# Graph layer with 8 experts: degrees counted by place in each group's 20 destinations, weight sums beside the node loop

### Which function is being tuned?

```python
deg = segment_sum(ones, col, N); dinv = where(deg > 0, rsqrt(deg), 0)
norm = dinv[row] * dinv[col]
xw = layernorm(x) @ gcn_W
z = tanh(segment_sum(xw[row] * norm[:, None], col, N) + gcn_b)
g = sigmoid(z @ gate_W + gate_b); xl = layernorm(x) @ lin_W + lin_b
x = x + batchnorm(relu((1 - g) * xl + g * z))
# then the experts, on layernorm(x):
xe = layernorm(xt)[None] * ln_g[:, None] + ln_b[:, None]
h = gelu(einsum('end,edh->enh', xe, W1) + b1); y = einsum('enh,ehd->end', h, W2) + b2
out = x + top-2 softmax-weighted sum of y
```

### What was edited?

- Degrees: for each tile, VectorE makes 20 masks of "destination minus the group's smallest equals w" (`near`). TensorE multiplies each of 20 x 4 strided quarters of them by a column of ones: 80 products count, for each group, the edges at each of its 20 places. A group's counts lie on 104 partitions in 40 columns; masks of the 40 counted nodes' low and high parts (`cell_lo`, `cell_hi`), the high one multiplied by the counts, give the histogram in 40 products.
- Weight sums: eight 1 MB slots in place of four, in halves. Three of W1 are summed ahead of the node loop; the other five of W1 and two of W2 in the node loop, two half sums in three steps; six of W2 in the first six chunks.
- The edge indices, the number of passes and W1's scales are made in the node loop's steps (`beside`); W2's scale in chunks 6 and 7.
- A second pass, which runs only where a group spans more than 20 destinations, counts the degrees again in the old way (left out below, as are most of the buffers' places).

```diff
+        near = WALL[:, NEAR0:NEAR0 + ET * WINDOW].rearrange("p (w t) -> p w t", w=WINDOW)
+        m0 = NEAR0 + ET * WINDOW
+        cell_lo = WALL[:, m0:m0 + NEAR * LOW].rearrange("p (t k) -> p t k", k=LOW)
+        cell_hi = WALL[:, m0 + NEAR * LOW:m0 + NEAR * (LOW + HIGH)].rearrange("p (t k) -> p t k", k=HIGH)
...
-        SLOTS = [S[:]] + [B[:, i * KD * H:(i + 1) * KD * H] for i in range(3)]
+        SLOTS = [WALL[:, 2 * i * KD * H:2 * (i + 1) * KD * H].bitcast(F32) for i in range(E)]
+        W2_ORDER = [h * E // 2 + e for e in range(E // 2) for h in range(2)]
...
-                raw = SLOTS[n % 4]
-                if n < E:
-                    sp.dma_start(raw.rearrange("p (k h) -> p k h", k=KD),
-                                 W1[n:n + 1, :, :].rearrange("a (k p) h -> p (a k) h", p=P)).then_inc(s_ring[n % 4], 16)
-                else:
-                    sp.dma_start(raw.rearrange("p (c d) -> p c d", c=KH), w2[n - E]).then_inc(s_ring[n % 4], 16)
-
-            for a in range(0, NT, 5):
-                sp.wait_ge(s_tlo, a + 5)
-                sp.dma_start(t_dram[a * P:(a + 5) * P, :].rearrange("(t p) d -> p t d", p=P), TT[:, a:a + 5, :]
-                             ).then_inc(s_t_st, 16)
+            for n in range(E):
+                sp.dma_start(SLOTS[n].rearrange("p (k h) -> p k h", k=KD),
+                             W1[n:n + 1, :, :].rearrange("a (k p) h -> p (a k) h", p=P)).then_inc(s_ring[n], 16)
...
-                last.then_inc(s_abs, 1)
-
-            act.wait_ge(s_mean, 1)
-            act.activation(nst[:, 3, :], nst[:, 2, :], ACT.Sqrt, bias=epst, scale=1.0 / D).then_inc(s_sq, 1)
+            def sums(n, k):
+
+                e, second = n % E, n >= E
+                if k == 0:
+                    act.wait_ge(s_ring[e], 32 if second else 16)
+                half = SLOTS[e][:, k * H:(k + 1) * H]
+                at = E * KD + e * KD + k if second else n * KD + k
+                last = act.activation(half, half, ACT.Abs, accum_out=asum[:, at:at + 1])
+                if k == 1:
+                    last.then_inc(s_abs, 1)
+            for n in range(3):
+                for k in range(KD):
+                    sums(n, k)
 
...
+                n = 3 + (s - 1) // 3
+                if s % 3 and n < E + 2:
+                    sums(n if n < E else E + W2_ORDER[n - E], s % 3 - 1)
...
+                    if not second and u < E - 2 and j in (5, 10):
+                        sums(E + W2_ORDER[2 + u], (j - 5) // 5)
+                    if second and isinstance(u, int) and u == E and j == 0:
+                        act.wait_ge(s_w_sc, 2)
+                    if not second and u == 0 and j == 0:
+                        act.wait_ge(s_w_sc, 1)
                     if j in (3, 8):
...
             for c in range(2):
                 last = pe.matmul(Q[2][:, c * ROWS:(c + 1) * ROWS], tmin_w[0:ROWS, c * P:(c + 1) * P],
                                  ident[0:ROWS, 0:ROWS], start=True, stop=True)
             last.then_inc(s_tmin_bc, 1)
+
+            pe.wait_ge(s_par, 16 * 8)
+            pe.transpose(PB[:, 0:PROWS], prow[0:PROWS, :], ident[0:PROWS, 0:PROWS]).then_inc(s_par_T, 1)
+
+            pe.wait_ge(s_near, 1)
+            for w in range(WINDOW):
...
+            pe.wait_ge(s_tmin, 3)
             pe.transpose(PB[0:1, SPAN0:SPAN0 + ROWS], tspan[0:ROWS, :], ident[0:ROWS, 0:ROWS]).then_inc(s_span_T, 1)
+            pe.wait_ge(s_gmax, 1)
+            pe.transpose(PA[0][0:1, 128:256], wam, ident[:]).then_inc(s_gmax_pe, 1)
+            pe.wait_ge(s_gmax, 2)
+            pe.matmul(PA[0][:, 256:257], ones[0:1, :], wamr[0:1, :], start=True, stop=True).then_inc(s_gmax_pe, 1)
 
             pe.wait_ge(s_masks, 1)
-            for t in range(ET):
-                mm = pe.matmul(Q[3][0:LOW, 0:HIGH], mask_lo[:, :, t], mask_hi[:, :, t], start=(t == 0), stop=(t == ET - 1))
-                if t == ET * 7 // 16:
-                    pe.wait_ge(s_gmax, 1)
...
-            link(dve.tensor_copy(lo16, lohi_i))
-            link(dve.tensor_scalar(lohi_i, dst_i, LOW.bit_length() - 1, None, ALU.arith_shift_right))
-            link(dve.tensor_copy(hi16, lohi_i))
-            dve.sem_inc(s_edges_done, 1)
-
+            dve.tensor_copy(tiles_of(dst_f), rows4(Q[0]))
+            dve.wait_ge(s_tmin_bc, 1)
+            link(dve.tensor_copy(gmin[:, 0:NG].rearrange("p (q c) -> p q c", c=2),
+                                 Q[2][:, 0:NG].rearrange("p (c q) -> p q c", c=2)))
+            link(dve.tensor_tensor(dst_rel[:].rearrange("p (g a) -> p g a", a=PAIR), dst_f.rearrange("p (g a) -> p g a", a=PAIR),
+                                   gmin[:, 0:NG].rearrange("p (g a) -> p g a", a=1).to_broadcast([P, NG, PAIR]), ALU.subtract))
+            link(dve.tensor_copy(rel16, dst_rel[:]))
+            for w in range(WINDOW):
+                last = dve.tensor_scalar(near[:, w, :], rel16, float(w), None, ALU.is_equal)
+            last.then_inc(s_near, 1)
...
             link(dve.tensor_copy(params[:], PB[:, 0:PROWS]))
             dve.tensor_scalar(halfb, params[:, CV + 2 * KD:CV + 3 * KD], 0.5, None, ALU.mult).then_inc(s_params, 1)
 
-            for j in range(LOW):
-                dve.tensor_scalar(mask_lo[:, j, :], lo16, float(j), None, ALU.is_equal)
-
...
-                                  ALU.mult).then_inc(s_tmin, 1)
+            link(dve.tensor_tensor(node.rearrange("r (c w) -> r c w", c=2), iota_c[0:ROWS, 0:WINDOW].rearrange("r (a w) -> r a w", a=1).to_broadcast([ROWS, 2, WINDOW]),
+                                   tmin[0:ROWS, :].rearrange("r (c a) -> r c a", a=1).to_broadcast([ROWS, 2, WINDOW]), ALU.add))
+            link(dve.tensor_copy(node_i, node))
+            link(dve.tensor_scalar(part_i, node_i, LOW - 1, None, ALU.bitwise_and))
+            dve.tensor_copy(node_lo, part_i)
+            link(dve.tensor_scalar(node_i, node_i, LOW.bit_length() - 1, None, ALU.arith_shift_right))
+            link(dve.tensor_copy(node_hi, node_i))
+
+            def spread(v, n):
+                return v.rearrange("p (t a) -> p t a", a=1).to_broadcast([ROWS, NEAR, n])
+
+            def steps_of(n):
+                return iota_c[0:ROWS, 0:n].rearrange("p (a n) -> p a n", a=1).to_broadcast([ROWS, NEAR, n])
+            dve.tensor_tensor(cell_lo[0:ROWS], spread(node_lo, LOW), steps_of(LOW), ALU.is_equal)
+            dve.tensor_tensor(cell_hi[0:ROWS], spread(node_hi, HIGH), steps_of(HIGH), ALU.is_equal)
+            dve.wait_ge(s_gcnw, 16)
+            dve.tensor_reduce(wam, gcnF, AX, ALU.max, apply_absolute_value=True).then_inc(s_gmax, 1)
+            dve.wait_ge(s_srcs, 48)
+            dve.tensor_copy(edge_sf[0:ROWS, :], edge_s[0:ROWS, :]).then_inc(s_edge_f, 1)
...
             dve.tensor_reduce(tspan[0:ROWS, :], tdif[0:ROWS, :], AX, ALU.max).then_inc(s_tmin, 1)
-
-            for j in range(HIGH):
-                last = dve.tensor_scalar(mask_hi[:, j, :], hi16, float(j), None, ALU.is_equal)
-            last.then_inc(s_masks, 1)
...
-            link(dve.tensor_reduce(npass_f, PB[0:1, SPAN0:SPAN0 + ROWS], AX, ALU.max))
-            link(dve.tensor_scalar(npass_f, npass_f, float((1 << 16) // WINDOW + 1), None, ALU.mult))
...
-                last = dve.bn_stats(svx[:, t, :], XIN[:, t, :])
-            link(last)
-            combine(svx).then_inc(s_mean, 1)
-            dve.wait_ge(s_gcnw, 16)
-            dve.tensor_reduce(wam, gcnF, AX, ALU.max, apply_absolute_value=True).then_inc(s_gmax, 1)
+            def row_stats(t0, t1):
+                for t in range(t0, t1):
+                    if t % XG == 0:
+                        dve.wait_ge(s_x[t // XG] if t < 4 * XG else s_xlast, 16)
+                    last = dve.bn_stats(svx[:, t, :], XIN[:, t, :])
+                return last
+            row_stats(0, 2 * XG)
+            dve.wait_ge(s_cells, 1)
+            link(dve.tensor_copy(cell16, PA[1][0:ROWS, 0:NEAR]))
+            dve.tensor_tensor(cell_hi[0:ROWS], cell_hi[0:ROWS], spread(cell16, HIGH), ALU.mult).then_inc(s_masks, 1)
             dve.wait_ge(s_gmax_pe, 1)
             dve.tensor_reduce(wamr[0:1, :], PA[0][0:1, 128:256], AX, ALU.max).then_inc(s_gmax, 1)
...
+
+            link(row_stats(2 * XG, NT))
+            combine(svx).then_inc(s_mean, 1)
...
+            def beside(s):
+
+                if s == 3:
+                    dve.wait_ge(s_edge_T, 2)
+                    link(dve.tensor_copy(tiles_of(src_i), rows4(PX)))
+                if s == 4:
+                    dve.tensor_copy(src_g.rearrange("p (u r) -> p u r", u=CHUNKS),
+                                    src_i.rearrange("p (u r) -> p u r", u=CHUNKS)[:, :, DENSE * PAIR:])
+                    link(dve.tensor_scalar(srcl_i, src_i, P - 1, None, ALU.bitwise_and))
+                if s == 5:
+                    dve.tensor_copy(src_lo[:], srcl_i)
+                if s == 6:
+                    link(dve.tensor_scalar(src_i, src_i, P.bit_length() - 1, None, ALU.arith_shift_right))
+                if s == 7:
```

(189 more changed lines are left out.)

200 lines of the change are left out of this document (119 added, 81 removed).

### What did one profiled run look like?

The page is one execution under the profiler, slowest core; times in us unless marked ns, Lnnn a source line. Parts: engine busy times, 40 slices in busy tenths (PEclk is TensorE's granted clock), DMA queues, the critical chain, the costliest instruction groups (busy, mean ns, idle before and its releaser), DMA issues.

```text
span 889.1 us, 20367 instructions
## 1 busy us (share of the span) xinstructions
PE 728.2 (82%) x6801; PEld 595.0 (67%) x6802; DVE 538.8 (61%) x1577; ACT 392.6 (44%) x730; POOL 333.3 (37%) x381
## 2 busy tenths in 40 slices
PE   0599989999999999684785129999999999999910
PEld 0598746666678888541385118999999899998810
DVE  6923787777778787378956934444444444444347
ACT  0772544444445555367744004444444444445500
POOL 1000027666667777342000561344334433343110
PEclk9999999999999999877555559999999999999965
DMA  8980235545457777691251000111111111111057
GB/s 283 386 278 1 90 131 153 167 140 152 159 172 245 230 236 229 230 332 50 86 193 59 0 24 25 49 49 47 47 48 52 47 47 52 48 48 44 20 191 266
DMA packets 60831, 113.44 MB, mean 128 GB/s; under 512 B 6835, under 2 KB 39895, under 8 KB 60378
## 3 DMA queue, kind: packets, MB, share of 16 engines
q1 hardware_dynamic: 47542, 76.82, 25.5%
q0 software_dynamic: 13056, 35.67, 12.7%
q10 hardware_dynamic: 164, 0.05, 0.0%
HBM read 87.02 MB, written 25.50 MB: 127 GB/s over the span
## 4 chain that ended last, share of the span: by engine, by line
PE 70%; DVE 15%; DMA 4%; POOL 4%; ACT 3%; issue 3%; SPq 0%; DVEq 0%; POOLq 0%; ACTq 0%
PE ph L1059 17%; PE ph L924 12%; PE pa L1076 8%; PE ph L1076 8%; PE pa L896 6%; PE ph L837 5%; PE pb L946 3%; POOL R L574 2%; PE px L956 2%; PE pa L870 2%; PE pb L1012 2%; DMA A<-expert_rows 2%; PE px L1044 2%; DVE WALL L1154 1%; PE ph L908 1%
## 5 line engine op out<-in xcount | busy, mean ns | idle before, releaser
L524 POOL DMA_INDIRECT WALL<-message_table,route x160 | 170.3, 1064 | 112.7 <-DMA message_table<-WALL 43.3
L805 ACT ACTIVATE A<-ph,params,small 128x256 f32<-128x256 f32 (+1 forms) x256 | 122.0, 534 | 165.4 <-PE ph L1059 165.4
L1059 PE MATMUL ph<-A,WALL 128*128 128x256 f16 (+1 forms) x1536 | 189.3, 262 | 2.4 <-ACT A L792 1.3
L924 PE MATMUL ph<-WALL 128*128 128x160 f16 x1600 | 151.1, 232 | 4.0 <-ACT WALL L678 4.0
L1648 DVE TENSOR_SCALAR A<-A,small 128x1024 f16<-128x1024 f32 (+1 forms) x64 | 43.2, 685 | 183.3 <-ACT A L805 183.3
L1059 PEld LDWEIGHTS ph<-A,WALL 128*128 x1536 | 139.8, 98 | 20.7 <-issue 3.7
L924 PEld LDWEIGHTS ph<-WALL 128*128 128x128 f16 x1600 | 115.7, 97 | 48.6 <-issue 15.5
L678 ACT ACTIVATE WALL<-pa 128x500 f16<-128x500 f32 x128 | 75.1, 587 | 121.6 <-PE pa L896 121.4
L604 POOL DMA_INDIRECT expert_rows<-R,route x56 | 55.4, 989 | 172.0 <-DVE R L1634 163.0
L1076 PE MATMUL pa<-WALL,A 128*128 x672 | 91.8, 273 | 0.0
L1287 DVE TENSOR_SCALAR R<-WALL 128x500 f16<-128x500 f16 x256 | 91.4, 357 | 0.0
(11 more groups left out here) (306 smaller groups left out, 960.4 us busy)
## 6 DMA issues: line engine op xcount, KB each, us to landing
S<-in_L_ffn_W SPq DMA_DIRECT2D x32, 512.0 KB, 4.0
B<-in_L_ffn_W SPq DMA_DIRECT2D x12, 1024.0 KB, 9.5
w_parts<-WALL SPq DMA_DIRECT2D x16, 512.0 KB
WALL<-w_parts SPq DMA_DIRECT2D x2, 4096.0 KB, 14.6
WALL<-in_x SPq DMA_DIRECT2D x8, 768.0 KB, 7.9
A<-expert_rows SPq DMA_DIRECT2D x6, 1024.0 KB, 7.3
S<-in_L_ffn_W SPq DMA_DIRECT2D x4, 1024.0 KB, 8.9
message_table<-WALL SPq DMA_DIRECT2D x5, 640.0 KB, 3.5
```

The lines of the kernel that those rows point to most:

```text
L524: pool.indirect_dma_start(out=GS[:, r, :], out_offset=None, in_=t_dram[:, :], in_offset=bass.IndirectOffsetOnAxis(ap=src_g[:, u * ROWS_G + ...
L805: last = act.activation(HF[:, c * SLOT_ROWS + h * w:c * SLOT_ROWS + (h + 1) * w], UP[:, c % 4, h * w:(h + 1) * w], ACT.Gelu, bias=params[: ...
L924: mm = pe.matmul(Z[i][:, m, 0:COLS], TT[:, t, v * D + m * P:v * D + (m + 1) * P], ACH[i][:, t, :], start=(t == 0 and v == 0), stop=(t == N ...
L1059: last = pe.matmul(UP[:, c % 4, h * rows:(h + 1) * rows], w[:, ds(e, 1), k, c * P:(c + 1) * P].rearrange("p a h -> p (a h)"), XT16[i][:, v ...
```

### How long did it take before?

| | before |
|---|---|
| median of 3 runs | 890.58 us |
| lowest, highest | 888.68, 890.89 us |
| the profiled execution's own time | 890.89 us |
| its span in the trace | 889.1 us |
| mean granted TensorE clock | 0.896 |
| PE, DVE, ACT, POOL busy | 728.2, 538.8, 392.6, 333.3 us |

### What was predicted before the run?

Ahead of the node loop, the prediction took VectorE's mask writes, then TensorE's 416 serial products, as the chain's longest stretches. 890.6 - 44 (removed) + 9 (loop) + 2 (chunks) = 857.6 us; predicted 857.5, range 849 to 869.

### What happened to the run time?

Faster: a run takes 4.5% less time than it did.

| | before | after |
|---|---|---|
| median | 890.39 us (4 runs) | 849.89 us (4 runs) |
| lowest, highest | 888.68, 890.89 | 848.59, 852.50 |
| the profiled execution, its span | 890.89, 889.1 | 852.5, 850.7 |
| granted TensorE clock | 0.896 | 0.893 |

The ratio is 0.955, with a 95% interval of 0.9528 to 0.9573: 40.5 us less, against 33 forecast. The profiled execution after the change is the slowest of the four.

What follows compares the result with a forecast made beforehand.

Steps and rivals of the forecast that it cites:

- The start of the loop: Ahead of the node loop: VectorE's remaining work sets the loop's start at 37 us, in place of 81.26.
- The items given: VectorE ahead of the loop: edges and tiles 10 us, masks 3.5, broadcast operations 9, statistics 8.3, small operations and links 5.
- The small operations: VectorE ahead of the node loop: small operations and links were estimated at 5 us.
- The three broadcast operations: VectorE ahead of the loop: two comparisons and a multiplication, 2,000 to 2,560 elements each, at 592 ns per 416, about 9 us.
- The account of the gain: Ahead of the node loop: removing nearly all mask writes and 376 products takes away 44 us.
- The cost in the loop: Node loop: 14.7 us of half sums on ScalarE and about 8 of index work on VectorE add 9 us.
- The chunks: Edge chunks: twelve more half sums on a ScalarE that waits there, with the scale work, add 2 us.
- The way to a slower result: Node loop: TensorE granted half its clock, loop 41 us longer instead of 9, chunk stalls 12: about 900 us; slower 0.02.

### Why was the prediction right, and which of its terms were off?

**Main cause.** The time fell from 890.39 to 849.89 us because the node loop of the graph layer ("the loop" below) starts 45.6 us earlier, at 35.64 us in place of 81.26. Two things stood ahead of that start, and both had to go. The 416 serial products of the degree histogram ended last, at 81.3 us: with 376 products of the old size, with a stride of 40 elements, put back behind the new histogram, the loop started at 78.0 us and the kernel took 893.9 us, more than before the change. The absolute sums of W1 and W2 ended at about 67 us, hidden behind the products: with all sums put back ahead of the loop and the rest of the change kept, the loop started at 68.8 us and the kernel took 883.8 us. What held it there were the loads of these 16 MB, for which the sums waited. So the new counting without the moved sums is worth 7 us, and with them 40.5; the moved sums with 376 more products in front of the loop are worth nothing.

ScalarE in the kernel before (start, duration, operation [idle before <- releaser]) shows the second thing behind the first:

```profile
64.86 1.91 ACT L644 ACTIVATE B<-B 128x2048 f32<-128x2048 f32 x1 [0.67 <-DMA B<-in_L_ffn_W]
66.68 0.19 ACT L644 ACTIVATION_READ_ACCUMULATOR B<-B 128x1 f32 x1
...
81.30 0.57 ACT L652 ACTIVATE nst<-ph,ones 64x25 f32<-64x25 f32 x2 [12.80 <-PE ph L837]
```

**The start of the loop** was forecast at 37 us from VectorE's work, and was 35.64. This step was right in its mechanism: the chain runs through VectorE from 20.27 us to the first tile without a wait, while the 120 remaining products stand beside it; only ahead of that VectorE waited 0.8 us for the load of gcn_W. Its sum was not clean. The items given (10, 3.5, 9, 8.3 and 5 us) add up to 35.8 and not to 37, and that this nearly meets the 35.64 is luck, as two of them erred by about 2 us in opposite directions. The small operations, with the wait, took about 7 us instead of 5. The three broadcast operations of 2,000 to 2,560 elements took 7.3 us instead of about 9. That estimate scaled up the 592 ns of a 416-element operation on float32, 1.4 ns an element, and with it the part of an operation that does not grow with its size. The type is not the reason. In the kernel before, on float32 too, 208 elements took 368 ns where 416 took 592:

```profile
L1180 DVE TENSOR_TENSOR dst_rel<-R,ph 128x208 f32<-128x208 f32 x2 | 0.6, 368 | 0.0
```

That is 1.08 ns for each further element and 144 ns besides, and with it the three operations come to 7.5 us. Between their own sizes, 2,000 and 2,560 elements of float16, an element costs 1.06 ns.

**The account of the gain** was incomplete. The prediction gave its 44 us to masks and products alone and spoke of the sums only as a cost in the loop. That the loop also waited for the sums, and that they would have held it at 68.8 us, stood in the trace of before: ScalarE's last sum ends at 66.9 us, and its wait for the histogram is the 12.8 us after its next root. The forecast start came out because it left the moved sums out of the work ahead of the loop; the price of a half change could not be read from it.

**The cost in the loop** is the term that was mis-sized: forecast 9 us, measured 4.5 from the loop's first transpose to the first chunk. The forecast took the added work (14.7 us on ScalarE, 8 on VectorE) rightly as more than the loop would swallow, but no row gave the 9. It scaled a busy stretch of 10 us (7.24 us of VectorE, 5.81 of ScalarE) to the whole old loop and came to 38 or 39 busy us for each engine. The whole old loop had less, 25.75 and 20.36 us of 38.1, and the new one has 32.7 and 32.4 of 42.4. Measured busy time in the loop grew by 12.0 us on ScalarE and 7.0 on VectorE. VectorE had waited 12.7 us for ScalarE in the old loop, and ScalarE 14.5 for TensorE, so most of the work went into time that was idle. Which engine costs the 4.3 us between the first and last product with gcn_W can't be said of one alone: with the sums cut to 8 of 1024 columns the 42.4 us became 41.8, with eleven steps of index work ahead of the loop 40.6, with both 39.0, against 38.1 before. These lengths fit two works that delay the same hand-over (VectorE, TensorE, ScalarE, VectorE), so that taking one away leaves the other's delay; which step's delay hides which was not followed tile by tile. Moving the index work ahead cost more than it gave: the start came 4.7 us later, and the kernel took 853.9 us.

**The chunks** were forecast at 2 us more. They took 226.7 us in place of 226.2: the 12 half sums vanish in ScalarE's waits for TensorE's products, which fell from 121.4 to 111.1 us. The 130.25 us at which the forecast let the chunks begin is only where the chain reaches them; their first product ran at 124.4 us, and at 83.3 after the change, which leaves the 4.5 and 0.5 as they are. With 4.5 and 0.5 in place of 9 and 2, and 45.6 in place of 44, the sum is 890.6 - 45.6 + 4.5 + 0.5 = 850.0 us. The profiled execution was 852.5 us; its part behind the chunks took 534.9 us in place of 532.7. In six variants of the changed kernel, none of which touches that part, it took 532.1 to 535.0 us. So the 2.2 us lie within what varies from run to run.

**The number.** The forecast of 857.5 us was 7.6 us too long, for a change that gave 40.5 in place of 33. All three terms erred in the same direction, by 1.6, 4.5 and 1.5 us, and the measured time lies only 0.9 us above the lower end of the stated range, 849 us. That it fell inside is partly luck.

**The way to a slower result**, half the clock for TensorE in the whole loop, did not happen. TensorE was busy 2.3, 7.0, 3.7 and 6.0 of each of the first four 10 us, and the granted clock was 1.00 (its upper level, 2.4 GHz) in each of them and throughout the loop. With the sums ahead it did nothing from 36 to 65 us, and the rows of the loop behind that have 1.00 as well. But the loop's first products are slow in every kernel, whatever the row of the clock says. A tile's four with gcn_W, on the chain before and after the change (start, duration):

```profile
82.44 2.08 PE pa L870 x4
84.94 1.71 PE pa L870 x4
87.04 0.88 PE pa L870 x4
```

```profile
36.77 2.09 PE pa L924 x4
...
42.99 0.88 PE pa L924 x4
```

The first tile's take 2.08 us before, 2.09 after, and 2.09 behind the 29 idle us with the sums ahead, against 0.88 later. The second tile's took 1.91 us before and 1.44 after, so at most half a us of the difference between the kernels lies in them; why they are slow stays open.

### What carries over to other kernels?

Before you price the removal of the work that ends last ahead of a stage, look up when the second and the third prerequisite of that stage end: the gain stops at the next one (here 68.8 us for the sums and their loads, 35.6 for VectorE). Work that moves beside a stage costs the stage less than its own length where its engine waits there, but two engines in one hand-over can each hold the stage alone, so an experiment that relieves one shows little; relieve both before you clear either. Price a long operation from the difference of two sizes and not from a short one scaled up. For counts by a sorted key, count relative to each group's window first: 120 products did what 416 had done, as long as no group spans more than its 20 destinations; otherwise the kernel counts again in the old way.

### What did the runs show of the hardware?

A row of matmuls with 64 columns of weights and 50 of data on 104 partitions, in float16, took 53 ns each with contiguous operands and 120 ns with strides of 40 elements (80 bytes). The old histogram, with strides of 832 bytes on 128 partitions, took 113 ns each, and the 80 products with 104 columns of weights and a stride of 8 bytes 100 ns each (8.0 us over 80). Records of TensorE's weight loads show it too: 157 ns contiguous, 217 ns with strides of 80 bytes (duration least/median/most, first and last start):

```profile
L904 PEld LDWEIGHTS ph<-WALL x376: 157/157/157, 30.6 to 50.6; 104*64 104x64 f16 x188
```

```profile
L904 PEld LDWEIGHTS ph<-WALL x376: 201/217/218, 30.7 to 75.6; 104*64 104x64 f16 x188
```

VectorE's operations on two tensors took 368 ns for 208 elements, 580 to 592 for 416, 2,242 for 2,000 and 2,825 for 2,560, the first two in float32 and the others in float16. An estimate from these four is some 140 ns and 1.05 ns an element, for either type.

The Trainium skill, "Advanced Engine Details and Errata", SBUF Cachelines, states a penalty where consecutive accesses fall in different lines of 16 bytes. The two runs agree in direction, with 53 against 120 ns; their kernels differ in nothing but the stride.

The Trainium skill, "TensorE: Matmul & The Clock Gate", LDWEIGHTS, gives a weight load as the number of columns over 1.2 in ns. By that the estimate for 64 columns is 53 ns; the contiguous row here agrees, with 53 ns a product. The rows with strides do not: 120 ns for 64 columns, and 100 ns for 104 columns, where the estimate by the page is 87 ns. There the measurement decides.
